# Perceiver block with two mixture-of-experts layers: reordered work behind the key loop

## What was changed

Nothing is computed otherwise but for the order of some sums. The products of the four heads with the own values go into one loop of their own, ahead of the wait for uT, and the products of uT follow in a second loop; the keep-up transposes there go from 8 to 2. The bias row of the output projection moves from behind the transposes of o to ahead of them, and the 8 keep-up transposes there become 2. In both layers TensorE forms the gate's logits (in layer 1 with their bias row) behind the hidden products of the first expert and no more ahead of them; ScalarE takes the gate's exponential behind the first expert's relu, and VectorE splits h of expert 0 in the middle of the gate's chain and that of expert 1 behind its end. The transpose of the weights and the product with b2 move some experts back, and so does the addition of that product. GpSimd waits for the weights of layer 2 before the W2 splits of its experts 2 to 7.

```diff
--- before.py
+++ after.py
@@ -33,7 +33,7 @@
 RING = 4
 KEEP = 6
 WARM_UP = 24
-KEEP_UP = 8, 8, 4, 18, 24
+KEEP_UP = 2, 2, 4, 18, 24
 QUARTERS = 2
 
 
@@ -430,7 +430,9 @@
             split_w2(2, E + 1)
             power(5, 1)
             gp.wait_ge(xn_ready, 2)
-            split_w2(E + 1, 2 * E)
+            split_w2(E + 1, E + 2)
+            gp.wait_ge(wgt_ready, 2)
+            split_w2(E + 2, 2 * E)
 
 
         @block.scalar
@@ -552,8 +554,6 @@
             for l in range(2):
                 act.wait_ge(xnT_in_psum, l + 1)
                 act.activation(latT[:].rearrange("p c n -> p (c n)"), bank[2][:, 0:DL], ACT.Copy).then_inc(xnT_ready, 1)
-                act.wait_ge(logits_max, l + 1)
-                act.activation(g_e[:], bank[3][:, 0:E], ACT.Exp, bias=g_max[:, 0:1]).then_inc(gate_exp, 1)
                 for e in range(E):
                     n = l * E + e
                     if e >= 2:
@@ -564,6 +564,9 @@
                         last = act.activation(hT[:, n % 2, c], bank[6 + n % 2][:, c * P:(c + 1) * P], ACT.Relu,
                                               bias=b1T[l][:, e * HC + c:e * HC + c + 1])
                     last.then_inc(h_ready, 1)
+                    if e == 0:
+                        act.wait_ge(logits_max, l + 1)
+                        act.activation(g_e[:], bank[3][:, 0:E], ACT.Exp, bias=g_max[:, 0:1]).then_inc(gate_exp, 1)
                     wait_count(act, y_in_psum, n - 1)
                     act.wait_ge(h_ready, n + 1)
                     act.activation(h_hi[n % 2], hT[:, n % 2], ACT.Copy).then_inc(h_hi_ready, 1)
@@ -790,6 +793,7 @@
                 link(dve.tensor_reduce(g_max[:, 1:2], g_e[:], AX_X, ALU.add))
                 link(dve.reciprocal(g_max[:, 2:3], g_max[:, 1:2]))
                 link(dve.tensor_scalar(p, g_e[:], g_max[:, 2:3], None, ALU.mult))
+                split_h(l * E)
 
                 link(dve.tensor_reduce(g_max[:, 0:1], p, AX_X, ALU.max))
                 link(dve.scalar_tensor_tensor(out=cand, in0=p, scalar=g_max[:, 0:1], in1=rank[:], op0=ALU.is_equal, op1=ALU.mult))
@@ -809,22 +813,23 @@
                     link(dve.tensor_tensor(g_max[:, 3:4], g_max[:, 0:1], g_max[:, 1:2], ALU.add))
                     link(dve.reciprocal(g_max[:, 2:3], g_max[:, 3:4]))
                     dve.tensor_scalar(wgt[:], w_b, g_max[:, 2:3], None, ALU.mult).then_inc(wgt_ready, 1)
-                split_h(l * E)
-                dve.wait_ge(wgtT_in_psum, l + 1)
-                dve.tensor_copy(wgtT[:], bank[4][0:E, 0:P]).then_inc(wgtT_ready, 1)
-
+                dve.wait_ge(wgt_ready, l + 1)
                 split_h(l * E + 1)
-                dve.wait_ge(b2_in_psum, l + 1)
-                link(dve.tensor_tensor(x_cur[l + 1][:], bank[5][:, 0:DL], x_cur[l][:], ALU.add))
                 for e in range(E):
                     n = l * E + e
                     dve.wait_ge(y_in_psum, n + 1)
                     last = dve.scalar_tensor_tensor(out=x_cur[l + 1][:], in0=bank[n % 2][:, 0:DL], scalar=wgt[:, e:e + 1],
-                                                    in1=x_cur[l + 1][:], op0=ALU.mult, op1=ALU.add)
+                                                    in1=x_cur[l + (e > 0)][:], op0=ALU.mult, op1=ALU.add)
                     last.then_inc(y_added, 1)
+                    if e == 1:
+                        dve.wait_ge(wgtT_in_psum, l + 1)
+                        dve.tensor_copy(wgtT[:], bank[4][0:E, 0:P]).then_inc(wgtT_ready, 1)
                     if e + 2 < E:
                         split_h(n + 2)
                     dve.wait_ge(y_added, n + 1)
+                    if e == 3:
+                        dve.wait_ge(b2_in_psum, l + 1)
+                        link(dve.tensor_tensor(x_cur[l + 1][:], bank[5][:, 0:DL], x_cur[l + 1][:], ALU.add))
 
 
         @block.tensor
@@ -958,25 +963,25 @@
             run_steps(pe, step, 3, LOOP_FIRST, LOOP_END, LAST, KEEP)
 
 
-            keep_up(KEEP_UP[0])
             pe.wait_ge(v_own_ready, 2)
             for h in range(H):
-                o = bank[7][:, h * (DH + 1):(h + 1) * (DH + 1)]
-                at_h = slice(place(h) * P, (place(h) + 1) * P)
-                pe.matmul(o, e_own[:, at_h], v_own[:, h], start=True, stop=False)
-                if h == 0:
-                    pe.wait_ge(uT_ready, 2)
+                pe.matmul(bank[7][:, h * (DH + 1):(h + 1) * (DH + 1)], e_own[:, place(h) * P:(place(h) + 1) * P], v_own[:, h],
+                          start=(h == 0), stop=False, skip_group_check=True)
+            keep_up(KEEP_UP[0])
+            pe.wait_ge(uT_ready, 2)
+            for h in range(H):
                 for c in range(2):
-                    last = pe.matmul(o, uT[:, c, at_h], wv[:, c, h], start=False, stop=(c == 1))
+                    last = pe.matmul(bank[7][:, h * (DH + 1):(h + 1) * (DH + 1)], uT[:, c, place(h) * P:(place(h) + 1) * P],
+                                     wv[:, c, h], start=False, stop=(c == 1), skip_group_check=True)
             last.then_inc(heads_in_psum, 1)
+            pe.wait_ge(small_loaded, 16 * SMALL)
+            pe.matmul(bank[4][:, 0:DL], ones_row[:], bo_row[:], start=True, stop=False)
             keep_up(KEEP_UP[1])
             pe.wait_ge(o_ready, 1)
             for c in range(CL):
                 last = turn(bank[2][:, c * P:(c + 1) * P], o_sb[:, c * P:(c + 1) * P])
             last.then_inc(oT_in_psum, 1)
             keep_up(KEEP_UP[2])
-            pe.wait_ge(small_loaded, 16 * SMALL)
-            pe.matmul(bank[4][:, 0:DL], ones_row[:], bo_row[:], start=True, stop=False)
             pe.wait_ge(oT_ready, 1)
             pe.wait_ge(w_loaded["woT"], 16)
             for c in range(CL):
@@ -989,13 +994,8 @@
                 for c in range(CL):
                     last = turn(bank[2][:, c * P:(c + 1) * P], lat[0][:, c * P:(c + 1) * P])
                 last.then_inc(xnT_in_psum, 1)
-                if l == 0:
-                    pe.matmul(bank[3][:, 0:E], ones_row[:], bg_row[:], start=True, stop=False)
+                pe.wait_ge(experts_loaded[l], 16 * 8)
                 pe.wait_ge(xnT_ready, l + 1)
-                for c in range(CL):
-                    last = pe.matmul(bank[3][:, 0:E], latT[:, c], wg[l][:, c], start=(l == 1 and c == 0), stop=(c == CL - 1))
-                last.then_inc(logits_in_psum, 1)
-                pe.wait_ge(experts_loaded[l], 16 * 8)
 
                 def hidden(e):
                     n = l * E + e
@@ -1018,18 +1018,24 @@
                     last.then_inc(y_in_psum, 1)
 
                 hidden(0)
+                if l == 0:
+                    pe.matmul(bank[3][:, 0:E], ones_row[:], bg_row[:], start=True, stop=False)
+                for c in range(CL):
+                    last = pe.matmul(bank[3][:, 0:E], latT[:, c], wg[l][:, c], start=(l == 1 and c == 0), stop=(c == CL - 1))
+                last.then_inc(logits_in_psum, 1)
                 hidden(1)
                 expert(0)
-
-                pe.wait_ge(wgt_ready, l + 1)
-                turn(bank[4][0:E, 0:P], wgt[:]).then_inc(wgtT_in_psum, 1)
                 hidden(2)
-                pe.wait_ge(wgtT_ready, l + 1)
-                pe.matmul(bank[5][:, 0:DL], wgtT[:], b2[l][:], start=True, stop=True).then_inc(b2_in_psum, 1)
                 for e in range(1, E):
                     expert(e)
                     if e + 2 < E:
                         hidden(e + 2)
+                    if e == 1:
+                        pe.wait_ge(wgt_ready, l + 1)
+                        turn(bank[4][0:E, 0:P], wgt[:]).then_inc(wgtT_in_psum, 1)
+                    if e == 2:
+                        pe.wait_ge(wgtT_ready, l + 1)
+                        pe.matmul(bank[5][:, 0:DL], wgtT[:], b2[l][:], start=True, stop=True).then_inc(b2_in_psum, 1)
 
 
 # ---- launch: one core; inputs and outputs as the reference has them ----
```

## The computation

```python
x = x + xattn(ctx_768, layernorm(x), mask, ...)      # softmax(q k^T + mask) v, heads joined, @ Wo.T + bo
...
# first layer: the best expert alone, by a softmax gate
gate_weights = softmax(x_flat @ Wg + bg)
top_idx, top_w = argmax(gate_weights), max(gate_weights)
hidden = relu(einsum('nd,edh->neh', x_flat, W1) + b1)
expert_outputs = einsum('neh,ehd->ned', hidden, W2) + b2
out = top_w[:, None] * take_along_axis(expert_outputs, top_idx)
...
# second layer: the best two, their weights scaled to a sum of one
probs = softmax(input @ Wg)
top_vals, top_idx = top_k(probs, 2)
top_vals = top_vals / sum(top_vals)
y = einsum('ebsh,ehd->ebsd', relu(einsum('ebsd,edh->ebsh', xm, W1) + b1), W2) + b2
out = sum(y * scores, axis=0)
```

## Baseline

| what | value |
|---|---|
| median of three executions (lowest, highest) | 378.93 us (377.93, 380.07) |
| the profiled execution's own time | 378.03 us |
| span of its profile | 376.1 us |
| last accumulating product of the loop starts | 302.11 us |
| normalised rows of layer 1 and of layer 2 end | 311.54 us, 343.64 us |
| PE, ACT, DVE, POOL busy in the span | 96%, 77%, 73%, 59% |
| share of the chain that ended last: PE, DVE, ACT | 90%, 3%, 3% |

### Profiler output for the unedited kernel

One profiled execution on the slowest core, in us unless ns is written; L12 is line 12 of the kernel. 1 busy time (PEld: TensorE's weight loads), 2 busy tenths in 40 slices (PEclk: granted clock), 3 DMA queues, 4 the chain that ended last, 5 costly groups with the idle time before them and its releaser, 6 DMA issues.

```text
span 376.1 us, 8910 instructions
## 1 busy us (share of the span) xinstructions
PE 362.6 (96%) x2772; PEld 314.7 (84%) x2772; DVE 275.6 (73%) x798; ACT 291.0 (77%) x553; POOL 223.2 (59%) x183
## 2 busy tenths in 40 slices
PE   7769999999999999999999999999999999998996
PEld 6457888888888888888888888888888788998995
DVE  5999988988988888888889889889864334335532
ACT  1549888889888888888888888888887735784784
POOL 2577757567566566566566576676664140676374
PEclk9989999999999999999999999999999999999999
DMA  8445454333444333554110111110000000000000
GB/s 271 157 127 181 156 155 134 108 100 123 153 154 130 91 114 125 153 153 130 44 40 23 42 29 34 42 31 13 0 2 3 0 3 0 2 0 2 3 0 14
DMA packets 21322, 28.61 MB, mean 76 GB/s; under 512 B 1443, under 2 KB 16692, under 8 KB 21300
## 3 DMA queue, kind: packets, MB, share of 16 engines
q1 hardware_dynamic: 20432, 27.73, 23.8%
q10 hardware_dynamic: 868, 0.61, 0.5%
HBM read 28.20 MB, written 0.13 MB: 75 GB/s over the span
## 4 chain that ended last, share of the span: by engine, by line
PE 90%; DVE 3%; ACT 3%; DMA 2%; issue 1%; SPq 0%; POOL 0%; ACTq 0%; DVEq 0%
PE bank L859 15%; PE s_banks L876 14%; PE bank L838 13%; PE bank L895 9%; PE bank L899 6%; PE bank L897 6%; PE bank L900 6%; PE bank L896 6%; PE bank L1016 6%; PE s_banks L1005 4%; PE bank L1005 3%; DMA x_in<-in_ctx 2%; ACT e_f L564 1%; ACT e_hi L569 1%; DVE x_stats L611 1%
## 5 line engine op out<-in xcount | busy, mean ns | idle before, releaser
L665 DVE TENSOR_TENSOR e_lo<-e_f,e_hi 128x512 fp32r<-128x512 f32 x98 | 85.3, 906 | 42.3 <-ACT e_hi L489 30.6
L384 POOL TENSOR_TENSOR k_rs<-k_ms,minus_half 128x8 f32<-128x8 f32 x49 | 90.8, 1854 | 23.1 <-DVE k_ms L659 23.1
L378 POOL TENSOR_TENSOR x_rstd<-x_var,minus_half 128x2 f32<-128x2 f32 x49 | 34.4, 703 | 71.7 <-DVE x_var L622 71.5
L489 ACT ACTIVATE e_hi<-e_f 128x512 fp32r<-128x512 f32 x98 | 61.5, 629 | 5.6 <-PE bank L900 1.0
L482 ACT ACTIVATE e_f<-s_banks,bias 128x512 f32<-128x512 f32 x98 | 62.7, 704 | 1.9 <-PE s_banks L876 1.9
L876 PE MATMUL s_banks<-q,kT 64*128 64x128 f32 x784 | 57.9, 288 | 0.0
L391 POOL TENSOR_TENSOR kn<-k_sb,k_rs 128x512 f32<-128x512 f32 x49 | 53.6, 1094 | 6.5
L876 PEld LDWEIGHTS s_banks<-q,kT 64*128 64x128 f32 x784 | 48.4, 190 | 8.8 <-issue 8.6
L859 PE MATMUL bank<-wk_hi,xT 128*128 128x256 f32 x196 | 51.4, 284 | 1.6 <-ACT k_sb L468 0.9
L859 PE MATMUL bank<-wk_lo,xT 128*128 128x256 f32 x196 | 50.9, 281 | 0.0
L895 PE MATMUL bank<-e_hi,x_hl 128*128 128x512 f32 x98 | 47.6, 485 | 0.0
(11 more groups left out here) (169 smaller groups left out, 759.1 us busy)
## 6 DMA issues: line engine op xcount, KB each, us to landing
x_in<-in_ctx SPq DMA_DIRECT2D x49, 192.0 KB, 2.4
w<-in_L_attn_W SPq DMA_DIRECT2D x8, 1024.0 KB, 6.4
w<-in_L_ffn_W SPq DMA_DIRECT2D x8, 1024.0 KB, 6.2
w<-in_wkvT SPq DMA_DIRECT2D x1, 512.0 KB, 4.6
w<-in_wlkvT SPq DMA_DIRECT2D x1, 512.0 KB, 5.7
w<-in_wqT ACTq DMA_DIRECT2D x1, 256.0 KB, 4.8
woT<-in_woT ACTq DMA_DIRECT2D x1, 256.0 KB, 6.2
x_nat<-in_x SPq DMA_DIRECT2D x1, 128.0 KB, 2.4
```

The lines of the kernel that those rows point to most:

```text
L384: gp.tensor_tensor(k_rs[:], k_ms[:], minus_half[:, 0:2 * H], ALU.pow).then_inc(k_rs_ready, 1)
L489: act.activation(e_hi[:, j], e_f32[:, j], ACT.Copy).then_inc(e_hi_ready, 1)
L665: dve.tensor_tensor(e_lo[:, j], e_f32[:, j], e_hi[:, j].bitcast(F32), ALU.subtract).then_inc(e_split, 1)
```

## Expected

The chain behind the untouched 302 us loop lies almost wholly on TensorE; 0.66 + 0.4 + 0 + 0.2, about 1.3 us, off 378.93 gives 377.6 us. No range was given; the strongest slower case was 379.8 us.

## Timing with the edit

About level: a run takes 0.43% less time than it did.

| | median | lowest to highest | executions |
|---|---|---|---|
| before | 378.35 us | 377.72 to 380.07 | 7 |
| changed | 376.61 us | 376.25 to 377.24 | 7 |

The ratio is 0.9957 (95% interval 0.9942 to 0.9972): 1.74 us less, between about 1.1 and 2.2 us. The profiled execution took 376.42 us, its span is 374.6 us.

What follows compares the result with a forecast made beforehand.

Steps and rivals of the forecast that it cites:

- Own products: Behind the loop, products of heads 1 to 3 leave TensorE's chain and run during the uT copy: 3 x 0.22 = 0.66 us saved.
- Bias row of the projection: Before the output projection: it can start about 0.5 us sooner, as transposed o was ready at 307.43; counted 0.4 us.
- a late end there: During VectorE's division: the bias product and two transposes filling that time may end up to 0.2 us late.
- Gate in layer 1: Ahead of the first expert's output: 0.36 us idle to win, all taken back by the gate's bias row; 0.
- Gate in layer 2: 0.42 us idle to win before the first expert's output, expert 1's split some 0.2 us late: 0.4 - 0.2 = 0.2 us.

## Looking back

### Why the prediction was right

The forecast was 1.3 us off 378.93 us, to 377.6 us; measured were 376.61 us and a difference of 1.74 us (1.1 to 2.2) between medians. The measured time lies 1.0 us below the forecast, and 0.6 us of that is the kernel before itself: its median is 378.35 us over seven executions, where the forecast had three. In the profiles the work from VectorE's copy of the loop's accumulators (uT) to the last expert got shorter by 1.27 us. Another 0.16 us lies ahead of that copy, in code that is the same; the rest of the 1.74 us no run assigns.

The cause is the work between the loop and the first layer norm. With the new order of the head products and of the projection's bias row alone, and the fewer idle transposes there, the kernel took 376.58 us (ratio 0.9964, 0.9949 to 0.998), the same as with the whole change, and the stretch from the uT copy to the normalised rows of layer 1 went from 8.75 to 7.56 us. The gate's new place alone gave 377.89 us (ratio 1.0, 0.9985 to 1.0015).

- **Own products, forecast 0.66 us, measured 0.70 us.** Before, TensorE did 8 idle transposes while uT was copied, and the own products of three heads afterwards, 0.22 us each. Putting them into that wait, in the place of 6 of the transposes, removes them from the chain. With this alone the stretch from the uT copy to the normalised rows took 8.05 us.
- **Bias row of the projection, forecast 0.4 us, measured 0.49 us.** It held 0.62 us between a finished copy and the product that needed it. Ahead of the transposes of o, the heads' result, and in the place of 6 idle transposes, it fills the time of VectorE's division. The 0.49 us is what the two head parts gave over the own products alone; the row by itself was not moved. The forecast took off 0.1 us for a late end there; there is none: in the changed kernel the transposes of o begin at 305.71 and VectorE ends o at 305.65, and before it was 306.57 after 306.52.
- **Fewer idle transposes are not the gain by themselves.** With the counts alone cut from 8 and 8 to 2 and 2, the stretch lost 0.04 us: the products wait for uT and for the division in their stead. They were filler in a wait; what counts is what else is put there.
- **Gate in layer 1, forecast 0, measured 0.14 us lost.** The two terms were both in the forecast: 0.36 us of idle time to be won, all of it taken back by the gate's bias row, which leaves the time of ScalarE's copy of the transposed rows, where TensorE waited anyway. The first is right: with the row put back there, the stretch from the normalised rows to the first output product is 5.46 us, against 5.83 us before, 0.37 us won. The second was mis-sized: the row costs 0.51 us (5.97 against 5.46 us), 0.31 us of its own and 0.19 us by which the product behind it is longer.
- **Gate in layer 2, forecast 0.4 - 0.2 us, measured 0.42 - 0.21 us.** The idle time ahead of the first output product goes (5.89 to 5.47 us). The split for expert 1 now follows the whole gate, 3.07 us on VectorE before, and TensorE waits 0.26 us for it. A split in the middle of that chain wasn't tried.
- **GpSimd's wait was not priced at all.** It belongs to the price of the gate's move. Before, the gate of layer 2 ended at 349.49 us and GpSimd's next W2 split began at 352.05:

```profile
352.05 2.37 POOL L425 TENSOR_TENSOR x_hl<-w,x_hl 128x1024 fp32r<-128x1024 f32 x1 [5.97 <-ACT x_hl L546]
```

With the gate later the two meet, unless GpSimd waits. With the wait taken out, the last instruction of the gate took 2.08 us instead of 0.23 and ended 0.02 us after GpSimd's split, TensorE waited 2.10 us for the split behind it, and the output products of layer 2 took 26.44 instead of 24.53 us. The wait saves 1.91 us, more than the 1.27 us by which the stretches got shorter in all; without it they are 0.64 us longer than before, and the kernel took 379.92 us (ratio to before 1.003, 1.001 to 1.005; part of that comes from the start of the program, told in the last section). The forecast had counted the gate's move as if the two never met, and came out right since the change kept them apart.

The Trainium skill, page "SBUF — State Buffer", section "Who interferes with whom", says that VectorE, in a mode that takes two ports or with two inputs from SBUF, and GpSimd share one pair of ports, which an instruction holds to its end, so that the later of the two blocks. The trace agrees: the gate's last instruction, begun 0.31 us after GpSimd's, ended 0.02 us after it. It also fits that the reciprocal between the two starts, with one input, went through in 0.16 us beside GpSimd; which mode of VectorE each used no run here shows.

So the mechanism of the gain was right. That the sum came within 0.03 us of the 1.27 us is in part luck: the head parts gave 0.13 us more than forecast, and the gate in layer 1 lost 0.14 us.

### What to carry to other kernels

Where an engine idles on purpose or waits at a handover, look for work that needs none of the awaited data, and put it there in program order: operands that were ready long ago, bias rows, first terms of a sum. Removing the filler alone gave 0.04 us here, real work in its place 1.19 us. Check too what leaves a wait: the gate's bias row, moved out of one, cost 0.51 us. When work is moved later on one engine, list what the other engines do at that time: one VectorE instruction of 0.23 us took 2.08 us where it met a GpSimd instruction of 2.37 us, and one semaphore wait was worth 1.91 us where the whole change gave 1.27.

### What the runs showed of the hardware

- A 128x8 VectorE instruction of 0.23 us took 2.08 us beside a GpSimd instruction of 2.37 us. It goes both ways: in the changed kernel GpSimd's W2 split, 2.35 to 2.39 us in the kernel before, took 2.88 us where VectorE's split (0.69 us) had begun 0.05 us before it, and the next VectorE split, begun during it, took 1.79 us. TensorE waited for neither of these two longer instructions.

```profile
351.24 2.88 POOL L425 TENSOR_TENSOR x_hl<-w,x_hl 128x1024 fp32r<-128x1024 f32 x1 [6.38 <-DVE wgt L815]
...
352.88 1.79 DVE L784 TENSOR_TENSOR xT<-e_f,e_hi 128x512 fp32r<-128x512 f32 x1 [0.60 <-ACT e_hi L572]
```

- A product over one row (the gate's bias, 1x8) between products over 128 rows cost 0.51 us, more than the gate's whole product without it, 0.35 us in the chain.
- The start of the program varies, in code that is the same. In six of the eight profiles the mean granted clock from 20 to 40 us was 0.91 to 0.93, and the uT copy began at 301.89 to 302.38 us. In the two others (fewer idle transposes alone, and the changed kernel without GpSimd's wait) it was 0.74, so more of that time lay at the lower level, 1.2 GHz, and the copy began at 303.89 and 303.79 us. In all eight TensorE had been busy 14.9 to 15.4 of the 20 us ahead of it. The 1.5 us between the kernel before and that with fewer idle transposes are more than the change is worth, and a reason to compare stretches and not spans.
